# A batch as the unit in self attention, two heads turned early in the context stages, and the sorted experts' weights loaded in the expert block

## The diff under test

In the self attention `attention` is replaced by a new function, `self16`. It projects q and k for all batches at once into PSUM, and a step is then one batch with its 16 heads in four PSUM banks; the row sums come from a column of ones beside the values. Layouts of wo and bv on the host follow it. In `cross16` turns 0 and 1 of a group stand together right behind the scores, ScalarE copies both of them and VectorE the other two; the output piece (O) moves one step later, and the order of the first pieces and of the projections changes. The 512-wide experts' weights are no longer issued in the self attention, nor the first half of the 1024-wide experts' weights in the context stage: `late` takes both halves, and they are issued at the head of the expert block.

```diff
 def cross16(...):
-    first = {"linear": ["B", "q", "k0", "k1"], "rope": ["B", "q", "k0", "s0", "k1", "s1"], "raw": []}[kind]
-    places = {"linear": {0: (["v01"], [], ["q"]), 1: (["v2"], [], ["k0"]), 2: (["R"], [], ["k1"]), 3: (["H"], ["O"], [])},
...
+    first = {"linear": ["q", "k0", "k1", "B"], "rope": ["q", "k0", "s0", "k1", "s1", "B"], "raw": []}[kind]
+    places = {"linear": {0: (["v01"], ["O"], []), 1: (["v2"], [], ["k0"]), 2: (["R"], [], ["q"]), 3: (["H"], [], ["k1"])},
...
-    STEPS = GROUPS_ALL + G
+    STEPS = GROUPS_ALL + G + 1
...
             def turn(i, j):
                 if at >= 2:
-                    if j == 2:
-                        pe.wait_ge(copied_act, i + 1)
-                    else:
-                        pe.wait_ge(copied_dve, 3 * i + (1 if j == 3 else j - 1))
+                    pe.wait_ge(copied_act if j >= 2 else copied_dve, 2 * i + j - 1)
...
                 if before_:
                     turn(i - 1, 0)
+                    turn(i - 1, 1)
                 for name, n in pieces(i, 0):
                     piece(name, n)
-                if before_:
-                    turn(i - 1, 1)
                 if 2 <= i <= GROUPS_ALL + 1:
                     values(i - 2)
...
             def copy_turned(i):
-                act.wait_ge(turned, 4 * i + 1)
                 if i >= 2:
                     act.wait_ge(heads_ready, i - 1)
-                nc.scalar.activation(probsT[:, 4 * i % 8, :], ps[0:KT, TURN[0], 0:3 * TQ], ACT.Copy).then_inc(copied_act, 1)
+                for j in range(2):
+                    act.wait_ge(turned, 4 * i + j + 1)
+                    nc.scalar.activation(probsT[:, (4 * i + j) % 8, :], ps[0:KT, TURN[j], 0:3 * TQ], ACT.Copy).then_inc(copied_act, 1)
...
                 for name, n in pieces(i, 0):
                     piece(name, n)
-                if 1 <= i <= GROUPS_ALL:
-                    copy_turned(i - 1, 1)
...
+def self16(nc, core, tag, A, xn, xnT, before, out, prefetch):
...
+        @block.sync
+        def _(sp):
+            prefetched, weights = prefetch
+            for to, src in weights:
+                sp.dma_start(to, src).then_inc(prefetched, 16)
...
+            def scores(n):
+                if n:
+                    pe.wait_ge(exped, 16 * n)
+                else:
+                    pe.wait_ge(q_read, 4)
+                    pe.wait_ge(k_read, 4)
+                for g in range(G):
+                    half, odd = g // 2, g % 2
+                    for j in range(4):
+                        rows = slice(32 * j, 32 * j + 32)
+                        last = nc.tensor.matmul(ps[0:TQ, j, g * TQ:(g + 1) * TQ], qm[rows, odd, half, n * TQ:(n + 1) * TQ],
+                                                kT[rows, half, n * TQ:(n + 1) * TQ], start=True, stop=True)
+                        if g == G - 1:
+                            last.then_inc(scored, 1)
...
+            for half in range(KD):
+                for chunk in range(2):
+                    project(wq, half, chunk, 2 * half + chunk)
...
+            for n in range(STEPS):
+                turning = 1 <= n <= B
+                if n < B:
+                    scores(n)
+                if turning:
+                    turn(n - 1, 0)
+                    turn(n - 1, 1)
+                for name, m in pieces(n, 0):
+                    piece(name, m)
+                if turning:
+                    turn(n - 1, 2)
+                    turn(n - 1, 3)
+                for name, m in pieces(n, 1):
+                    piece(name, m)
+                if turning:
+                    values(n - 1)
+                for name, m in pieces(n, 2):
+                    piece(name, m)
...
+        @block.scalar
...
+            for n in range(STEPS):
+                turning = 1 <= n <= B
+                if turning:
+                    copy_turned(n - 1, 0)
+                if n < B:
+                    for j in range(4):
+                        act.wait_ge(max_ready, 4 * n + j + 1)
+                        if j == 2 and turning:
+                            copy_turned(n - 1, 2)
+                        for g in range(G):
+                            nc.scalar.activation(probs[:, n % 2, j, g * TQ:(g + 1) * TQ], ps[0:TQ, j, g * TQ:(g + 1) * TQ], ACT.Exp,
+                                                 bias=nmax[:, n % 2, j, g:g + 1]).then_inc(exped, 1)
...
+        @block.vector
...
+                if n < B:
+                    for j in range(4):
+                        dve.wait_ge(scored, 4 * n + j + 1)
+                        nc.vector.tensor_reduce(nmax[:, n % 2, j, :], ps[0:TQ, j, 0:G * TQ].rearrange("p (g k) -> p g k", g=G), AX.X, ALU.max,
+                                                negate=True).then_inc(max_ready, 1)
+                        if j == 1 and turning:
+                            copy_turned(n - 1, 1)
...
 def network(...):
-            attention(nc, core, "s0", "self", {**const, **sub("L0_ffn_", dict(
-                wq="wq", wk="wk", wv="wv", bq="bq", bk="bk", bv="bv", wo="wo", bo="out_proj_b")), "mask": A["mask_quarter"]},
-                x, gate(4), xn, xnT, lambda: layernorm_all(nc, core, "l1a", x, xn, xT=xnT, settle=True), out=y,
-                prefetch=(landed, [[up[n], down[n]] for n in range(B)]))
+            self16(nc, core, "s0", {**sub("L0_ffn_", dict(
+                wq="wq", wk="wk", wv="wv", bq="bq", bk="bk", bv="bv", wo="wo", bo="out_proj_b")), "mask": A["mask_quarter2"]},
+                xn, xnT, lambda: layernorm_all(nc, core, "l1a", x, xn, xT=xnT, settle=True), y, (landed, []))
...
-            sparse_experts(nc, core, "e0", "hier", moe, xn, xnT, gates, y, 512, w1, w2, (landed, 16 * 16), sorted_x[0], sorted_y[0], normal)
+            sparse_experts(nc, core, "e0", "hier", moe, xn, xnT, gates, y, 512, w1, w2, (landed, 16 * 16), sorted_x[0], sorted_y[0], normal, late=up + down)
...
-                    prefetch=(landed, [[u] for u in up]))
+                    prefetch=None)
...
-            sparse_experts(nc, core, "e2", "top1", moe, xn, xnT, gates, y, 1024, w1, w2, (landed, 16 * 16), sorted_x[1], sorted_y[1], normal, late=down)
+            sparse_experts(nc, core, "e2", "top1", moe, xn, xnT, gates, y, 1024, w1, w2, (landed, 16 * 16), sorted_x[1], sorted_y[1], normal, late=up + down)
```

More of the change, by code:

```diff
@@ L970, in cross16 @@
     TURN, OUT, PIECE = (4, 5), 6, 7
-    first = {"linear": ["B", "q", "k0", "k1"], "rope": ["B", "q", "k0", "s0", "k1", "s1"], "raw": []}[kind]
-    places = {"linear": {0: (["v01"], [], ["q"]), 1: (["v2"], [], ["k0"]), 2: (["R"], [], ["k1"]), 3: (["H"], ["O"], [])},
-              "rope": {0: (["v01"], [], ["q"]), 1: (["v2"], [], ["k0"]), 2: (["R"], ["s0"], ["k1"]), 3: (["H"], ["O", "s1"], [])},
-              "raw": {0: ([], [], []), 1: ([], [], []), 2: (["R"], [], []), 3: (["H"], ["O"], [])}}[kind]
+    first = {"linear": ["q", "k0", "k1", "B"], "rope": ["q", "k0", "s0", "k1", "s1", "B"], "raw": []}[kind]
+    places = {"linear": {0: (["v01"], ["O"], []), 1: (["v2"], [], ["k0"]), 2: (["R"], [], ["q"]), 3: (["H"], [], ["k1"])},
+              "rope": {0: (["v01"], ["O"], []), 1: (["v2"], [], ["k0"]), 2: (["R"], ["s0"], ["q"]), 3: (["H"], ["s1"], ["k1"])},
+              "raw": {0: ([], ["O"], []), 1: ([], [], []), 2: (["R"], [], []), 3: (["H"], [], [])}}[kind]
     def pieces(i, at):
@@ L979, in pieces @@
         for name in places[i % G][at]:
-            m = n - 1 if name in "RHO" else n if name[0] == "v" else n + 1
+            m = n - 2 if name == "O" else n - 1 if name in "RH" else n if name[0] == "v" else n + 1
             if 0 <= m < B:
@@ L1088, in _ @@
                 else:
[L1089 to L1095, removed]
+                    for k in ((None, 0, 1) if n == 0 else (0, None, 1)):
+                        if k is None:
+                            pool.wait_ge(piece_read, number["q", n])
+                            for odd in range(2):
+                                g_.tensor_tensor(q_cos[:, odd, :, :], q_sb[:, 0, :, :], bcast(cosq[:, odd, :], 1, KD), ALU.mult).then_inc(q_turned, 1)
+                                g_.tensor_tensor(q_sin[:, odd, :, :], q_sb[:, 1, :, :], bcast(sinq[:, odd, :], 1, KD), ALU.mult).then_inc(q_turned, 1)
+                            pool.wait_ge(q_turned, 4 * n + 4)
+                            g_.tensor_tensor(qm[p][:], q_cos[:], q_sin[:], ALU.add).then_inc(qm_ready, 1)
+                            continue
                         pool.wait_ge(piece_read, number[f"k{k}", n])
@@ L1194, in values @@
                 p = n % 2
-                pe.wait_ge(copied_act, i + 1)
-                pe.wait_ge(copied_dve, 3 * i + 3)
+                pe.wait_ge(copied_act, 2 * i + 2)
+                pe.wait_ge(copied_dve, 2 * i + 2)
                 if g == 0:
@@ L1326, in copy_turned @@
                 dve.wait_ge(turned, at + 1)
-                if j == 1 and i >= 2:
+                if j == 2 and i >= 2:
                     dve.wait_ge(heads_ready, i - 1)
@@ L2319, in layouts @@
```

(6 more changed lines are left out.)

168 lines of the change are left out of this document (added).

## The program it belongs to

```python
x = x + tanh(g_xattn[0]) * L0_xattn(layernorm(x), ctx)      # 16 heads of 64, cosine
x = x + tanh(g_ffn[0])   * L0_ffn(layernorm(x))             # self attention, then 8 experts of 512
x = x + tanh(g_xattn[1]) * L1_xattn(layernorm(x), ctx)      # 16 heads of 16, linear projections
x = x + tanh(g_ffn[1])   * L1_ffn(layernorm(x))             # 8 SwiGLU experts, four per token
x = x + tanh(g_xattn[2]) * L2_xattn(layernorm(x), ctx)      # 16 heads of 16, no projections
x = x + tanh(g_ffn[2])   * L2_ffn(layernorm(x))             # 8 experts of 1024, one per token
x = x + tanh(g_xattn[3]) * L3_xattn(layernorm(x), ctx, mask)  # rotary, masked
x = x + tanh(g_ffn[3])   * L3_ffn(layernorm(x))             # linear plus low rank
...
def _mha(x, wi, bi, wo, bo):                                # inside L0_ffn, hd = 16
    q, k, v = split(x @ wi.T + bi, 3)
    scores = einsum('bhqd,bhkd->bhqk', heads(q), heads(k)) / sqrt(hd)
    o = einsum('bhqk,bhkd->bhqd', softmax(scores), heads(v))
    return merge(o) @ wo.T + bo
```

## Baseline

| | |
|---|---|
| timed runs, median (lowest to highest) | 2198.5 us (2189.36 to 2204.36) |
| profiled execution, own time | 2200.43 us |
| span of its profile | 2198.6 us |
| mean granted TensorE clock | 0.889 |
| TensorE busy | 1801.9 us, 82% |
| VectorE busy | 1254.8 us, 57% |
| ScalarE busy | 796.7 us, 36% |
| GpSimd busy | 267.4 us, 12% |
| HBM read, written | 83.63 MB, 10.09 MB |

### Its profile

How to read it: one execution, slowest core, us unless ns; L and a number is a source line. 1 busy time by engine, 2 the same in 40 slices (tenths; PEclk the granted TensorE clock), 3 DMA queues, 4 the chain that set the end, 5 groups by cost and what they waited for, 6 DMA issues and landing times. The chain is left out here.

```text
span 2198.6 us, 34729 instructions
## 1 busy us (share of the span) xinstructions
PE 1801.9 (82%) x12166; PEld 1307.0 (59%) x12166; DVE 1254.8 (57%) x2531; ACT 796.7 (36%) x1875; POOL 267.4 (12%) x307
## 2 busy tenths in 40 slices
PE   0499999997588592999599999998797797399977
PEld 0255555555466361666488888887565475266654
DVE  3456666665556425567566666766687222465662
ACT  1154444443234130555233333332554121144430
POOL 0000000000000101200023222321210101132210
PEclk7699999999689595999799999999799698599985
DMA  4200000000500112000111111110431501100000
GB/s 147 86 8 8 8 7 7 7 0 5 177 1 0 39 46 64 15 22 8 39 40 38 55 40 38 38 56 9 134 101 38 192 29 34 56 15 15 15 10 17
DMA packets 71455, 91.58 MB, mean 42 GB/s; under 512 B 9579, under 2 KB 61930, under 8 KB 71278
## 3 DMA queue, kind: packets, MB, share of 16 engines
q1 hardware_dynamic: 69710, 82.73, 12.2%
q0 software_dynamic: 1536, 3.67, 0.5%
q10 hardware_dynamic: 96, 3.67, 0.5%
HBM read 83.63 MB, written 10.09 MB: 43 GB/s over the span
## 5 line engine op out<-in xcount | busy, mean ns | idle before, releaser
L1337 DVE TENSOR_REDUCE a_nmax<-ps 112x2 f32<-112x750 f32 x192 | 171.2, 933 | 109.7 <-PE ps L1168 68.3
L1188 PEld LDWEIGHTS ps<-ident,a_probs 112*125 112x125 f32 x1152 | 155.4, 190 | 86.4 <-DVE a_probsT L1329 43.4
L1188 PE MATMUL ps<-ident,a_probs 112*125 112x112 f32 x1152 | 193.3, 290 | 13.1 <-DVE a_probsT L1329 13.1
L1259 ACT ACTIVATE a_probs<-ps,a_nmax 112x375 f32<-112x375 f32 x384 | 188.5, 574 | 11.5 <-DVE a_nmax L1337 10.8
L1676 PE MATMUL ps<-e_x_high,e_w_high 128*114 128x448 f32 (+1 forms) x432 | 161.0, 373 | 23.7 <-DVE e_down_low L1801 14.1
L1677 PE MATMUL ps<-e_x_low,e_w_high 128*114 128x448 f32 (+1 forms) x432 | 159.4, 369 | 0.0
L1678 PE MATMUL ps<-e_x_high,e_w_low 128*114 128x448 f32 (+1 forms) x432 | 159.4, 369 | 0.0
L1329 DVE COPY a_probsT<-ps 125x336 f32<-125x336 f32 x288 | 136.1, 500 | 28.5 <-PE ps L1188 26.5
L222 PE MATMUL ps<-ident,xn 112*128 112x112 f32 x144 | 29.2, 398 | 148.9 <-DVE xn L182 136.9
L1735 ACT ACTIVATE e_sig<-ps 114x448 f32<-114x448 f32 (+1 forms) x108 | 58.6, 542 | 217.2 <-PE ps L1678 217.2
L1775 DVE TENSOR_TENSOR e_gated<-ps,e_sig 114x448 f32<-114x448 f32 (+1 forms) x108 | 66.9, 620 | 107.6 <-ACT e_sig L1735 107.6
(11 more groups left out here) (358 smaller groups left out, 3850.8 us busy)
## 6 DMA issues: line engine op xcount, KB each, us to landing
e_w<-in_L_ffn_W SPq DMA_DIRECT2D x16, 1024.0 KB, 10.1
e_w_loaded<-in_L_ffn_W SPq DMA_DIRECT2D x36, 341.0 KB
e_w<-in_L_ffn_w SPq DMA_DIRECT2D x16, 512.0 KB, 8.9
a_cT<-in_ctxT SPq DMA_DIRECT2D x16, 375.0 KB, 3.0
e_down_loaded<-in_L_ffn_W SPq DMA_DIRECT2D x18, 228.0 KB
sorted_x<-in_zeros ACTq DMA_DIRECT2D x2, 1792.0 KB, 12.5
e_x_tile<-sorted_x SPq DMA_DIRECT2D x14, 256.0 KB, 2.8
sorted_y<-e_o_tile SPq DMA_DIRECT2D x28, 128.0 KB, 1.7
```

What stands on the lines that cost most here:

```text
L1188: last = nc.tensor.transpose(ps[0:KT, TURN[at % 2], t * TQ:(t + 1) * TQ], probs[:, at % 8, t * KT:(t + 1) * KT], ident[0:TQ, 0:TQ])
L1259: nc.scalar.activation(probs[:, (4 * i + j) % 8, :], ps[0:TQ, j, 0:CK], ACT.Exp, bias=nmax[:, i % 8, j:j + 1]).then_inc(exped, 1)
L1337: nc.vector.tensor_reduce(nmax[:, i % 8, 2 * pair:2 * pair + 2], ps[0:TQ, 2 * pair:2 * pair + 2, 0:CK], AX.X, ALU.max, negate=True).then_i ...
```

## Expected

It took small per-head steps to bound the old self attention, ScalarE the new one, and TensorE the context stages. 2198.5 - 58 (self attention) - 10 (context) + 26 + 2 (weights) = 2158 us, range 2120 to 2190 us.

## Measured

New time over old: 0.9722, so faster.

| | before | after |
|---|---|---|
| timed runs, median (lowest to highest) | 2193.93 us (2187.12 to 2204.36) | 2133.81 us (2131.07 to 2136.93) |
| ratio, after to before | | 0.9722, 95% interval 0.9677 to 0.9768 |
| span of the profile | 2198.6 us | 2132.2 us |
| mean granted TensorE clock | 0.889 | 0.907 |
| TensorE, VectorE, ScalarE busy | 1801.9, 1254.8, 796.7 us | 1741.4, 1176.2, 808.2 us |

A forecast was written before the change was run, and what follows sets the result against it.

The forecast's parts named there:

- What bounded the old self attention: Old self attention, 18.5 us a batch: no engine full, small steps head by head, 128 exponentials of 351 ns, reads of 198 ns.
- ScalarE sets the pace of the new step at 8 to 9 us a batch: New self attention: 16 exponentials 5.6 us, three copies about 1.6 us, uncovered scores and first maximum 1 to 1.5 us.
- The old stage as 148 us, the new as 90: Self attention: about 68 us for eight batches plus some 22 us for projections and tail, saving about 58 us.
- The context stages, 10 us of gain: Context stages: TensorE 96 and 91% busy; moving one copy from VectorE to ScalarE takes back only idle rest, 10 us.
- The late weights, 26 and 2 us: Expert blocks: 16 MB ahead of the first gathered tile cost the 1024-wide experts about 26 us, the 512-wide 2 us.
- The rival of 2225 us: New self stage at half clock, 15 us a batch, saves 15 us; weights cost 35, context gains nothing; slower given 0.05.

## Looking back

### Why the prediction was right about the direction and the range, and wrong about the pace of both self attention steps

The main cause of the 60 us gain is the new self attention step. With it alone, the context stages and the weights as before, the kernel took 2117.2 us against 2200.4 us, and the stage 91.0 us in place of 167.4 us. Inside the step the gain has several parts, priced from two ends. In the old stage, leaving the q and k pieces out of six of the eight batches took 28.9 us off. In the new stage, scores ordered so that TensorE's row groups can't work side by side cost 22.5 us, and turned heads copied one by one 5.4 us. These prices were not measured in one kernel and don't sum to the 76.4 us; how the rest divides stays open.

**What bounded the old self attention: this step failed.** The prediction called it a chain of small steps, head by head, with an exponential and an accumulator read for each, in which no engine is full. Leaving out all 128 reads shortened the stage by 3.1 us only. TensorE was nearer to full than this says: in a batch at a granted clock of 1.00 it was busy 13.1 of 16.4 us, and with all score matmuls doubled its busy time grew by 2.45 us and the batch by 1.45 us. (The stage as a whole grew by 8.3 us only, as the clock was higher: 0.95 from 600 to 700 us, against 0.88.) The rest stood between the heads: the projections of the next batch, their masked queries and the output, each in the same queues as the heads. The write of the masked queries took VectorE 2.21 us, and TensorE waited 2.0 us for it in every batch. Shortening only this write in six batches took 16.3 us off the stage: at full clock a batch took 14.8 in place of 16.4 us, and the clock, which had fallen behind the wait in four of those six batches (0.50 for 5.0 us in one of them), stayed at 1.00. The new step projects once for all batches, and its clock was 1.00. A copy of turned heads whose matmul had ended at 684.08 us started at 686.14 us, within 0.1 us of the end of the 2.21 us write ahead of it. The Trainium skill's page "PSUM — Partial Sum Buffer", section "Engine vs sequencer instructions", states that the queues of ScalarE, VectorE and GpSimd are strict FIFO and that matmuls complete in program order; the trace agrees with this copy. The runs leave the remaining share between output piece, values piece and heads undivided.

**ScalarE sets the pace of the new step at 8 to 9 us a batch: this step failed too, though its time is near.** It multiplied 16 by the duration of an exponential, 351 ns. Exponentials overlap: eight took 2.06 us, 16 take 4.2 us, and the step 7.01 us. ScalarE was done 0.49 us before the next scores started. The step runs through the scores on TensorE, then 3.9 us of maxima, scaled heads and copies on VectorE without a pause (608.86 to 612.75 us), then the value and output matmuls, behind which the next scores stand. That ScalarE's sum came within 1 to 2 us of this chain is partly luck. TensorE's four row groups working side by side are needed for it: with the scores ordered so that they can't, the stage took 113.3 us, and ScalarE was done 1.3 us before the next scores.

**The old stage as 148 us, the new as 90: both terms mis-sized.** The old one was counted to the last row at hand, 709.9 us, but the layer norm behind it starts at 722.8 us. Counted from 9.5 us behind the start of the first layer norm, where the new stage's first projection stands, the old one took 158 us and the new one 81 us. In the new one the steps were too large in the sum (8.5 against 7.0 us), the projections and the tail a little too small (22 against about 25 us). The saving was 76.6 us, not 58.

**The context stages, 10 us of gain: seen in one stage, and not resolved in the kernel's time.** With only their order changed the first took 8.2 us less (191.0 against 199.2 us), and TensorE, busy 95% there before and 98% after, was not too full for it. In the second no gain shows: 162.3 us with the old order and 163.8 with the new, and kernels with the same new order differ by 3 us there (162.5 to 165.4 us). In this stage TensorE had waited for VectorE's copies (6.2 us from 1560 to 1680 us of before), and now waits for ScalarE's exponentials (15.2 us from 1480 to 1600 us of after); that the second copy on ScalarE is the reason fits this, but no run separates it. The third's differences are within what it shows between runs with the same code (256.9 and 263.9 us). The whole kernel took 2117.2 us with the old order and 2111.9 us with the new, with overlapping intervals.

**The late weights, 26 and 2 us: right in mechanism, a little large in size.** With the weights put back where they were the kernel took 2111.9 us against 2133.8 us; the 1024-wide experts took 175.8 us in place of 194.2 us, 18.4 us, and the 512-wide ones 121.3 us in place of 124.4 us, 3.1 us. The error is in 28 us for 8 MB: that was read from the arrival of the gathered tile, which waited for the scatter and not for the weights (it was issued at 1733.1 us, 9.7 us after the issue of the last weights had ended). 16 MB and the tile took 1673.05 - 1625.23 = 47.8 us, less than 24 us for 8 MB. That taking the transfers out of the attention would hardly help it held: that stage took 162.5 to 165.4 us without and 163.8 us with them. The tile behind the weights landed 8.7 us after its issue and not 2.8 us. The Trainium skill's page "DMA: Bandwidth & Descriptors", section "Queues, rings and completion order", states that each DMA engine consumes a ring's descriptors in order; the trace agrees with this landing.

The two larger errors went the same way, the self attention 19 us better and the weights 7 us better than counted, which is why 2133.8 us lies 24 us below the 2158 us forecast. It lies within the range of 2120 to 2190 us because that was wide. The direction did not hang on the wrong step, as the old stage's time was read from the trace and not from its cause. The rival of 2225 us, a new self stage at half clock at 15 us a batch, did not come: the step ran at a granted clock of 1.00.

### What to carry to other kernels

Where a loop's step carries both many small items and a few pieces of the next round, look at the time between two items with and without a piece between them before naming an engine: here the items were at 0.46 us where nothing stood between them, and by that count the pieces were more than half of the loop. Work that can be done for all rounds at once belongs ahead of the loop: here one write of 2.21 us in VectorE's queue stopped TensorE for 2.0 us in every batch, and in four of six batches a lower clock came on top. When an experiment moves the clock as well, compare stretches at the same granted clock: doubling the score matmuls seemed to cost about 40% of the added work over the stage, and cost about 60% in a batch at full clock. Weights that a stage needs at its start are best issued in an earlier stage; here the version with the new step and the old place of the weights was 22 us faster than the whole change.

### What the runs showed of the hardware

- A wait of TensorE of 2.0 us at the same place of six batches was followed by a lower granted clock in four of them (0.50 for 5.0 us in one) and by 1.00 in two; the eight projection matmuls behind it took 2.05 us at the lower clock and 1.15 us at the full one. Where the wait was 0.38 us the clock stayed at 1.00 in all six.
- The order of 16 matmuls of 32 rows decides whether they overlap: 1.05 us when neighbours use different row groups, 2.50 us when they share one, both at full clock.
- ACTIVATE's duration in a profile isn't its rate: in the new step 112x112 exponentials with a mean of 414 ns ran eight in 2.06 us.
- Adding work to an engine that waits can go with a higher clock: with the score matmuls doubled the granted clock from 600 to 700 us was 0.95 in place of 0.88.
